# An attention and expert kernel on eight cores: the second gates in one piece, a root moved to the end, and thirteen filler matmuls

**Profile.** How to read it: one execution, slowest core, us unless ns; L and a number is a source line. 1 busy time by engine, 2 the same in 40 slices (tenths; PEclk the granted TensorE clock), 3 DMA queues, 4 the chain that set the end, 5 groups by cost and what they waited for, 6 DMA issues and landing times. The chain is left out here.

```text
span 545.0 us, 7665 instructions; the slowest of 8 cores (540.2 to 545.0 us)
## 1 busy us (share of the span) xinstructions
PE 503.2 (92%) x2890; PEld 279.2 (51%) x2890; DVE 346.9 (64%) x582; ACT 265.4 (49%) x373; POOL 269.8 (49%) x166
## 2 busy tenths in 40 slices
PE   3987989999999999999999999999787969898997
PEld 2644434444444444444444444367563635566697
DVE  3576686677776766766876767777574777640312
ACT  2523355554534545354475445447263844555743
POOL 0350967876686686668569669014352202232000
PEclk9876999999999999999999999999799989998999
DMA  7201001110100100101001005300000487640000
GB/s 206 85 10 40 2 1 40 42 38 3 40 2 3 39 2 3 39 2 41 2 2 40 3 2 145 103 0 1 1 1 5 76 165 165 127 155 2 1 0 11
DMA packets 12804, 22.38 MB, mean 41 GB/s; under 512 B 4831, under 2 KB 7968, under 8 KB 12640
## 3 DMA queue, kind: packets, MB, share of 16 engines
q1 hardware_dynamic: 12704, 21.89, 16.2%
q10 hardware_dynamic: 64, 0.02, 0.0%
HBM read 16.92 MB, written 0.25 MB: 32 GB/s over the span
## 5 line engine op out<-in xcount | busy, mean ns | idle before, releaser
L612 POOL TENSOR_TENSOR psum_k<-psum_k,prob 128x1024 f32<-128x1024 f32 x90 | 215.6, 2396 | 90.4 <-DVE psum_k L780 73.6
L752 DVE TENSOR_REDUCE mx<-look 128x2 f32<-128x1024 f32 x123 | 150.6, 1225 | 82.1 <-PE look L921 82.0
L654 ACT ACTIVATE prob<-lane 128x1024 f32<-128x1024 f32 x128 | 124.7, 1022 | 144.8 <-PE lane L948 102.2
L971 PE MATMUL pv<-prob,c_all 128*64 128x512 f32 x512 | 124.4, 605 | 0.0
L921 PE MATMUL look<-k_lead,q_lead 64*128 64x512 f32 x246 | 61.2, 494 | 6.6 <-DVE mx L752 6.6
L971 PEld LDWEIGHTS pv<-prob,c_all 128*64 128x64 f32 x512 | 30.9, 136 | 60.2 <-issue 43.7
L921 PEld LDWEIGHTS look<-k_lead,q_lead 64*128 64x128 f32 x246 | 23.5, 188 | 72.8 <-DVE mx L752 54.3
L948 PE MATMUL lane<-q_lead,step_lead 64*128 64x512 f32 x256 | 51.9, 401 | 0.0
L948 PE MATMUL lane<-q_lead,step_rest 64*128 64x512 f32 x256 | 51.3, 397 | 0.0
L948 PE MATMUL lane<-q_rest,step_lead 64*128 64x512 f32 x256 | 50.9, 394 | 0.0
L1406 POOL TENSOR_TENSOR hid_rest<-hid,hid_lead 128x512 fp32r<-128x512 f32 x16 | 20.6, 1286 | 46.7 <-ACT hid_lead L1352 46.7
(11 more groups left out here) (321 smaller groups left out, 718.9 us busy)
## 6 DMA issues: line engine op xcount, KB each, us to landing
w_all<-in_experts SPq DMA_DIRECT2D x9, 512.0 KB, 3.5
rb<-scratch_sums SPq DMA_DIRECT2D x14, 256.0 KB
whole<-in_experts SPq DMA_DIRECT2D x3, 512.0 KB, 3.5
kk<-k_head SPq DMA_DIRECT2D x3, 512.0 KB, 6.9
kk<-kr SPq DMA_DIRECT2D x1, 1536.0 KB, 13.5
cs<-in_cs SPq DMA_DIRECT2D x1, 1024.0 KB, 5.9
hidden<-in_hidden SPq DMA_DIRECT2D x1, 768.0 KB, 9.7
fkb<-in_fkb SPq DMA_DIRECT2D x1, 520.0 KB, 8.1
```

What stands on the lines that cost most here:

```text
L612: nc.gpsimd.tensor_tensor(total, total, prob[kt][:, :, :], ALU.add).then_inc(summed, 1)
L654: nc.scalar.activation(prob[kt][:, :, :], lane[kt % 2][:, :, :], ACT.Exp, scale=D0 ** -0.5).then_inc(exp_done, 1)
L752: nc.vector.reduce_max(mx[g % 2][:, x % 2, :, x // 2], look_of(g, x)[:, :, :], AX.X).then_inc(look_read, 1)
L971: ins = nc.tensor.matmul(pv[D0 * h:D0 * (h + 1), :], m.c_all[:, kt, :], prob[kt][:, h, :], start=(kt == 0), stop=(kt == NT - 1))
```

**Timings so far.**

| | us |
|---|---|
| median of 3 runs | 550.19 |
| lowest and highest run | 545.88, 551.14 |
| the profiled execution, its time | 546.75 |
| the profiled execution, span of the slowest core | 545.0 |
| spans of the 8 cores | 540.2 to 545.0 |
| busy: TensorE, VectorE, ScalarE, GpSimd | 503.2, 346.9, 265.4, 269.8 |

**Reference program.**

```python
x = x + L0_attn(layernorm(x))      # 16 heads of 64, softmax over 1024 keys
x = x + L0_ffn(layernorm(x))       # 8 experts, the best two of a softmax, silu(a) * b
x = x + L1_attn(layernorm(x))      # causal in blocks, rotary part shared by the heads
x = x + L1_ffn(layernorm(x))       # router, shared expert, 8 experts, the best two

# L0_ffn:
probs = softmax(xt @ router_w.T); scores, idx = top_k(probs, 2)
scores = scores / sum(scores); gate = scatter(idx, scores)
h = einsum('nh,ehd->end', xt, up_proj)
hidden = silu(h[..., :D]) * h[..., D:]
out = einsum('ne,enh->nh', gate, einsum('end,edh->enh', hidden, down_proj))
```

**Modification.** In `middle`: `index_two` and `write_gates` are called straight behind `choose_two` (turn 6) and no longer at turn 7, behind that turn's `hidden`. TensorE takes `down(6)` ahead of `turn_gates` instead of behind `up(9)`, and `spread(8)` straight behind `turn_gates`, ahead of `up(9)`. ScalarE copies the gates ahead of `leading(7)`. The square root for layer 1's first block, with its reciprocal and four normalising operations, moves from turn 13 to behind the last turn; the hand-written load of the root's table at the very end goes. The last turn's remaining part is subtracted by VectorE. The filler matmuls at the end of `middle` are two instead of three. In layer 1, GpSimd's clearing of `v_all` also waits for `xn_ready`. In layer 0's opening 13 filler matmuls of 128x512 are added: 3 behind `small_products`, 4 ahead of the transpose of the first maxima, 6 behind the tenth look.

```diff
+def keep_clocked_fast(nc, k_lead, bank, n):
+    for _ in range(n):
+        nc.tensor.matmul(bank, k_lead[:, 0:P], k_lead[:, 0:BLK], start=True, stop=True)
...
             small_products()
+            pe.wait_ge(k_kept, 1)
+            keep_clocked_fast(nc, m.k_lead, tr[0][:, :], 3)
...
                 elif kind == "s":
                     look_at(g, x)
+                    if LOOKS0 * g + x == LOOKS_OPENING - 1:
+                        keep_clocked_fast(nc, m.k_lead, pv[:, :], 6)
                 elif kind == "m":
+                    if g == 0:
+                        keep_clocked_fast(nc, m.k_lead, pv[:, :], 4)
                     await_work((kind, g, x))
...
             def down(n):
-                pe.wait_ge(rest_done, n + 1)
+                if n < TURNS - 1:
+                    pe.wait_ge(rest_done, n + 1)
+                else:
+                    pe.wait_ge(last_rest, 1)
...
                 up(n)
-                if n == NEXP + 1:
-                    spread(NEXP)
-                if n not in (NEXP, NEXP + 1):
-                    spread(n)
-                if n == NEXP + 1:
+                if n != GATE:
                     spread(n)
...
-                if n >= LAG:
+                if n >= LAG and n != GATE + 1:
                     down(n - LAG)
...
                 elif n == GATE:
+                    down(n - LAG + 1)
                     turn_gates()
+                    spread(n)
...
-            keep_clocked(nc, m.ident, m.out_t, h1[0], 3)
+            keep_clocked(nc, m.ident, m.out_t, h1[0], 2)
...
         def _(act):
                 silu(n)
+                if n == GATE:
+                    await_aside(act, "gates", SECOND)
+                    act.wait_ge(spread_done, NEXP)
+                    nc.scalar.copy(m.gate_t[0:2 * NEXP, :], aside[0:2 * NEXP, :]).then_inc(rows_ready, 1)
                 leading(n - 1)
...
-                if n == GATE:
-                    (the same copy of the gates)
-                if n == FINISHED:
-                    (the root of std_first)
...
             leading(TURNS - 1)
+            act.wait_ge(m.aggr_done, 2 * NBLK + 1)
+            nc.scalar.activation(m.std_first[:, :], m.mv[:, 0:TPB, 1], ACT.Sqrt, bias=m.eps[:, 0:1]).then_inc(tabled, 1)
             keep(SECOND)
-            load_sqrt_table(nc, m)
...
         def _(pool):
-            for n in range(TURNS):
+            for n in range(TURNS - 1):
...
                     choose_two(nc, m, link)
-                elif n == GATES_AT:
                     index_two(nc, m, link)
                     write_gates(nc, m, link, SECOND, gating)
-                elif n == FINISHED:
-                    (reciprocal of std_first, xn_first)
...
+            v.wait_ge(lead_done, TURNS)
+            v.wait_ge(down_done, TURNS - R)
+            nc.vector.tensor_tensor(rest[LAST_SLOT][:, :], hid[LAST_SLOT][:, :], lead[LAST_SLOT][:, :], ALU.subtract
+                                    ).then_inc(last_rest, 1)
+            v.wait_ge(tabled, ROOT_FIRST)
+            (reciprocal of std_first, xn_first)
             add(SECOND)
...
             pool.wait_ge(transposed, 1)
+            pool.wait_ge(xn_ready, 1)
             nc.gpsimd.memset(m.v_all[:, :, :, :], 0.0).then_inc(v_cleared, 1)
```

More of the change, by code:

```diff
@@ L924, in look_at @@
                 if at < LOOKS0:
-                    nc.tensor.matmul(pv[:, :], m.k_lead[:, 0:P], m.k_lead[:, 0:BLK], start=True, stop=True)
+                    keep_clocked_fast(nc, m.k_lead, pv[:, :], 1)
             def scores(g, kt):
@@ L1161, in middle @@
         TURNS = NEXP * NBLK
+        LAST_SLOT = (TURNS - 1) % R
         SECOND = 1
@@ L1183, in middle @@
         lead_done, rest_done, down_done = sem("lead_done"), sem("rest_done"), sem("down_done")
-        ob_ready, added = sem("ob_ready"), sem("added")
+        ob_ready, added, last_rest = sem("ob_ready"), sem("added"), sem("last_rest")
         sums_filled, inverted = sem("sums_filled"), sem("inverted")
@@ L1192, in middle @@
         NORMALISE, LOGITS, GATE = 4, 5, 8
-        ROOT_AT, CENTRE_AT, EXP_AT, CHOOSE_AT, GATES_AT = 2, 2, 6, 6, 7
-        FINISHED = NEXP + LAG + 2
+        ROOT_AT, CENTRE_AT, EXP_AT, CHOOSE_AT = 2, 2, 6, 6
         HEADS = 4
@@ L1384, in _ @@
                     nc.scalar.activation(m.ex[:, :, :], m.lg[:, :, :], ACT.Exp).then_inc(tabled, 1)
-                if n == GATE:
-                    await_aside(act, "gates", SECOND)
-                    act.wait_ge(spread_done, NEXP)
-                    nc.scalar.copy(m.gate_t[0:2 * NEXP, :], aside[0:2 * NEXP, :]).then_inc(rows_ready, 1)
-                if n == FINISHED:
-                    act.wait_ge(m.aggr_done, 2 * NBLK + 1)
-                    nc.scalar.activation(m.std_first[:, :], m.mv[:, 0:TPB, 1], ACT.Sqrt, bias=m.eps[:, 0:1]).then_inc(tabled, 1)
                 if last_down(n) is not None:
@@ L1488, in _ @@
                     choose_two(nc, m, link)
-                elif n == GATES_AT:
                     index_two(nc, m, link)
                     write_gates(nc, m, link, SECOND, gating)
-                elif n == FINISHED:
[L1493 to L1498, removed]
                 if n >= 2 and last_down(n - 2) is not None:
                     add(last_down(n - 2))
+            v.wait_ge(lead_done, TURNS)
[3 more added lines that the diff above has]
+            v.wait_ge(tabled, ROOT_FIRST)
+            nc.vector.reciprocal(m.rstd_first[:, :], m.std_first[:, :]).then_inc(centred, 1)
+            v.wait_ge(centred, 2)
+            for t in range(TPB):
+                nc.vector.tensor_scalar(m.xn_first[:, t, :], m.x[:, t, :], m.mv[:, t, 0:1], m.rstd_first[:, t:t + 1],
+                                        ALU.subtract, ALU.mult)
             add(SECOND)
```

**Effect.** The edit saved 1.3% of the run time.

The changed kernel took 540.47 us (median of 4 runs, 540.03 to 541.18), and the kernel before 548.93 beside it. The ratio is 0.9867, with a 95% interval of 0.9829 to 0.9904: 7.3 us of 548.93, where the two medians lie 8.5 us apart. The profiled execution took 540.03 us; its slowest core, again core 2, had a span of 538.3.

What follows compares the result with a forecast made beforehand. Savings in the middle and opening, where TensorE is not kept busy, should come through whole. Middle 6.9 us plus opening 1.3 sum to 8.2; from 550.19, with a lowest earlier run of 545.88, it said 541.0, range 535.0 to 547.0.

Steps and rivals of the forecast that it cites:

- The gates: Middle, second block's gates: index and writing straight behind the choice, spread ahead of the up product; 3.7 us net saved.
- The root: Middle, turn 13: table load and reload leave GpSimd idle 2.74 us; moved behind the last lead, 2 us saved.
- The last subtraction on VectorE: End of the middle: the last subtraction on VectorE gives about 0.3 us.
- One filler fewer and the clearing of v_all: Middle and its surroundings: one filler fewer about 0.4 us, clearing no longer beside the 2.62 us normalisation about 0.5.
- The opening: Layer 0's opening, half-clock windows 25-30 and 40-45 us: 2 us if fillers hold the clock, 0 if not; 1.3 average.
- The way to a slower time: Opening and turns 7 to 9: half-clock fillers and stalls take back 8 us and 2 more, 552 us; over 1% slower 0.04.

**Why the prediction was right, and where its steps missed.**

Predicted were 541.0 us; measured were 540.47 us beside 548.93 for the kernel before, a gain of 7.3 us by the ratio of 0.9867 and of 8.5 by the medians. The sum of the forecast's terms, 8.2 us, gives 542.0 from the 550.19 that it started from; the last 1.0 us down to 541 was taken off for the lowest execution before, 545.88. The main cause of the gain is the way of the second block's gates through the middle. With the gates put back in two pieces, and TensorE's and ScalarE's order with them, the kernel took 543.2 us where the whole change took 540.5, and the stretch between the silus of turns 8 and 10 was 11.6 us again instead of 7.6. Without any filler in the opening the kernel took 542.6 us, 0.9889 of the time before; with these fillers alone 545.0, 0.9936. The stretches below lie between two marks in the trace, and each figure is the median of the 8 cores of one profiled execution, if nothing else is said. A core keeps the clock of TensorE at a place if the granted clock stays at full there (2.4 GHz), and loses it if it falls to half (1.2 GHz).

- **The gates, forecast 3.7 us net.** Measured 4.3 us from turn 8's silu to turn 10's (11.9 to 7.6), and 3.0 on the slowest core, whose clock fell there after as before (window 380 to 385 us after, 0.66 of full). The mechanism was right, the size between the two. The forecast told of VectorE's order and of TensorE's, and both count: against the 11.6 us with the gates put back, writing them early with TensorE's and ScalarE's order left as before brought 1.3 us on cores whose clock fell in the stretch, the order of TensorE and ScalarE 1.4 to 1.5 more, and a clock that did not fall the last 1.3. The forecast had no term for this last part; it came on 20 of 32 cores.
- **The root, forecast 2 us: mis-sized.** The term was read from an idle time of GpSimd, 2.74 us. With the root alone put back at turn 13 the stretch from turn 13's silu to the middle's last copy was 9.93 us instead of 9.36, so it is worth 0.6. The idle time was that of an engine with slack: turn 14's silu came 1.7 us late and turn 15's only 0.2, its up product having been done in the meantime; the last lead and the last copy came 0.6 late.
- **The last subtraction on VectorE, forecast 0.3 us.** 0.6 by difference: the same stretch was 10.55 before and 9.93 with the root alone put back. It was not tried by itself.
- **One filler fewer and the clearing of v_all, forecast 0.9 us.** 1.0: from the middle's last copy to the first write of `k_head` in layer 1, 16.26 us became 15.27, in every kernel with both edits. Which of them brought it was not tried apart.
- **The opening, forecast 1.3 us on average, 0 if the clock is not held.** This step failed in its argument. It said that VectorE was busy for 4.41 of 5 us in the half-clock window of 25 to 30 us, so that a faster TensorE would bring little there. Over all kernels, the cores that keep the clock at 24 us need 12.3 us from the first query product to the first `top_q` reduction, and those that lose it 15.0 to 16.5: 2.7 to 4.2 us more. The cores before could have shown it. Core 0 of the kernel before, its window of 25 to 30 us with it, and then core 2, from the first row maxima to `top_q`:

```profile
25.18 1.22 DVE L752 TENSOR_REDUCE mx<-look 128x2 f32<-128x1024 f32 x1
...
35.37 0.17 DVE L757 TENSOR_REDUCE top_q<-mx 128x8 f32<-128x16 f32 x1
```

```profile
25.00:30.00 5.00, 4.87 (x25) 2.73 (x23) 5.00 (x6) 2.76 (x5) 5.00 (x6) 1.00 0.32 111
```

```profile
25.90 1.23 DVE L752 TENSOR_REDUCE mx<-look 128x2 f32<-128x1024 f32 x1
...
33.72 1.23 DVE L752 TENSOR_REDUCE mx<-look 128x2 f32<-128x1024 f32 x1 [0.76 <-PE look L921]
...
38.98 0.17 DVE L757 TENSOR_REDUCE top_q<-mx 128x8 f32<-128x16 f32 x1
```

  Core 0 takes 10.2 us, core 2 takes 13.1. In 25 to 30 us the clock of core 0 was 1.00 and VectorE busy for all 5.00 us: 4.41 was not full. Most of the loss lies behind that window: in 30 to 35 us VectorE was busy for 3.13 us on core 2 and for 4.79 on core 0. The last ten fillers took the stretch from the first `top_q` to the first exponential from 6.39 to 5.15 us, on every core (6.2 to 6.6 before, 5.1 to 5.2 after); this 1.24 us is close to the 1.5 forecast for that window. By the time, the opening's fillers were worth 3.5 us added alone (interval 1.6 to 5.4) and 2.1 beside the other edits, not 1.3. They do not end the falls of the clock: on all 42 cores that kept it at 24 us and have the last ten fillers, it fell between 43 and 48 us, in the attention loop.
- **Why the sum still came out.** In part by luck. The medians of the stretches add up to 11.0 us (2.7, 1.2, 4.3, 1.2, 1.0, 0.6), and between the two profiled executions the median core gained nearly that, 10.2. About 4 of the 11.0 hang on the clock at 24 us and at the gates, and the profiled execution was the best of four in this: the median core of the four took 532.7, 536.8, 534.8 and 536.9 us, and 542.0 to 546.0 in 25 executions of the kernel before, so it gained some 7.5 us as a rule. The slowest core gained about as much. That the other executions lost the clock more often is likely by the spans, but not shown, as no trace of them is kept. An opening undervalued and a root overvalued met a clock that the forecast had not counted core by core.
- **The way to a slower time did not come in the stretches that the change touches.** The forecast's worst case was fillers at half clock that do not lift it, and a clock that falls again at the gates. Both happened on core 2 of the profiled execution, and none of the stretches became longer by its median: there the first stretch of the opening took 16.1 us and 15.9 before, that of the gates 8.9 and 11.9. Behind the first `k_head` all kernels need 116.8 to 118.0 us, so the medians show nothing given back in layer 1; single cores do: with opening fillers TensorE waited there for one copy by DMA for 1.1 to 1.9 us and not 0.8 to 1.0.

The Trainium skill, in "TensorE: Matmul & The Clock Gate", section "What's actually happening", says that the gate's window is free-running and does not start with the kernel. The traces agree as far as they go: cores that run the same instructions lost the clock at different places, at 24 us on six cores before and at 36 us on the other two, and at the gates on 12 of 32 cores with the same order.

**What to carry to other kernels.**

Price a stall where its consumers meet again, not by the idle time of an engine behind it: 2.74 us of idle GpSimd were worth 0.6. Where a late value must be spread before a product, write it early and put the spread ahead of independent work that waits for the same engine: the first brought 1.3 us, the second 1.4, and the shorter wait let many cores keep their clock for 1.3 more. When the metric is the slowest of several cores, compare the cores of the trace before: those that kept the clock already show what holding it is worth. And look at the spans of all executions before a figure of the profiled one is called the rule.

**What the runs showed of the hardware.**

- A `tensor_tensor` operation on VectorE with both inputs in SBUF took seven times as long beside a subtraction on GpSimd. Core 2 after, `oh<-iota,idxf` and GpSimd's part of turn 6:

```profile
377.83 1.26 POOL L1418 TENSOR_TENSOR hid_rest<-hid,hid_lead 128x512 fp32r<-128x512 f32 x1 [2.66 <-ACT hid_lead L1366]
377.87 1.27 DVE L1150 TENSOR_TENSOR oh<-iota,idxf 128x32 f32<-128x32 f32 x1
379.06 0.18 DVE L1151 TENSOR_TENSOR lg<-iota,idxf 128x32 f32<-128x32 f32 x1
```

  The like operation behind it took 0.18, and the slow one ended with GpSimd's (379.14 and 379.09 us). So 1.1 us of the gates' way is left in that overlap. It was not tried to take it out. The way before had such a place too, core 2:

```profile
382.85 1.26 POOL L1406 TENSOR_TENSOR hid_rest<-hid,hid_lead 128x512 fp32r<-128x512 f32 x1 [0.42 <-ACT hid_lead L1352]
...
383.19 0.94 DVE L1129 TENSOR_TENSOR col<-top,col 128x4 f32<-128x4 f32 x1
384.05 0.15 DVE L1130 TENSOR_TENSOR col<-top,col 128x4 f32<-128x4 f32 x1
```

  The Trainium skill, in "SBUF — State Buffer", section "SBUF: two separate sides", has the pair of ports that VectorE and GpSimd share as an exclusive lock held for a whole instruction, taken on VectorE's side by instructions in a two-port mode, or by those with two SBUF inputs against a GpSimd instruction that reads SBUF; the trace agrees for these two, and the normalisation, 2.62 us beside the clearing of v_all and 1.11 without it, looks the same.
- In layer 1's attention TensorE's clock fell on some cores at a wait for a copy by DMA. On two cores of each of five of the experiments' kernels, and on none of before, after or the kernel without opening fillers, it fell between 462 and 469 us. Those ten cores took 118.4 to 123.1 us from the first `k_head` to the end, all others 115.5 to 119.7: core 4 with the root put back ended at 542.5 us, core 2 with the fillers alone at 544.0. In four of the five the slowest core was one of them, so it hides small differences. TensorE waits there for `qq<-q_head`. Core 4 of the kernel before, and core 4 with the root put back, whose clock fell at 467.4 us:

```profile
472.14 0.70 PE L1771 MATMUL ring<-kk,qq 128*128 128x512 f32 x2 [0.77 <-DMA qq<-q_head]
```

```profile
466.99 0.85 PE L1789 MATMUL ring<-kk,qq 128*128 128x512 f32 x2 [1.71 <-DMA qq<-q_head]
```

  This wait took 0.8 to 1.0 us on all 16 cores of the two kernels without opening fillers, and 1.1 to 1.9 on all 48 of the six with ten or thirteen of them. The clock fell on ten of the 48, each with a wait of 1.4 us or more, from its end to 2 us behind it, and stayed full on others with as long a one. The changed kernel and the one without opening fillers differ in these fillers alone, and so do the kernel before and the one with the fillers alone. So the fillers give something back in layer 1: a longer wait on every core, and on some a fall of the clock. Why the copy comes later with them stays open.
